# One image tower kernel: a rotated schedule with two query and key buffers, later loads, and its second and third stages in one block

### What does this kernel compute?

```python
def tok(x, w1, ..., w12, alpha, gamma):        # x (16, 512, 64, 2), heads of D = 8
    ecg, pcg = x[..., 0], x[..., 1]
    ecg_out = attn(ecg@w4, pcg@w5, pcg@w6) + alpha * attn(ecg@w1, ecg@w2, ecg@w3)
    pcg_out = attn(pcg@w10, ecg@w11, ecg@w12) + gamma * attn(pcg@w7, pcg@w8, pcg@w9)
    return concatenate([ecg_out, pcg_out], -1)  # attn: softmax(q k^T / sqrt(8)) v

def mix(x, We1, be1, We2, be2, Wk1, bk1, Wk2, bk2):
    embs = relu(x @ We1 + be1) @ We2 + be2      # 128 -> 256 -> 128
    kq = relu(x @ Wk1 + bk1) @ Wk2 + bk2
    K, Q = kq[..., :64], kq[..., 64:]
    return softmax(Q @ K^T) @ embs

def ffn(x, Wr, W1, b1, W2, b2):                 # E = 8 experts, F = 512, C = 1024
    x_flat = x.reshape(8192, 128)
    probs = softmax(x_flat @ Wr, axis=0)        # over all tokens
    vals, idx = top_k(probs.T, 1024)            # each expert's tokens
    h = gelu(x_flat[idx] @ W1 + b1)
    out = vals[..., None] * (h @ W2 + b2)
    return zeros_like(x_flat).at[idx].add(out)

h = tok(x, ...)
h = h + mix(layernorm(h), ...)
h = h + ffn(layernorm(h), ...)
```

### What was edited?

Five things are done.

- `q_st` and `k_st` get two buffers, by parity of the image; a stack step waits for the second pass of the image two back instead of one back. The loop's body holds two turns.
- The step lists of all engines and the PSUM banks are replaced by others. The two lists of TensorE differ by a rotation of the turn, and in the order of steps within it.
- The tables of stage two (the largest, `iota`, is 1024 KB) and the weights of the first two experts are loaded behind the AUG of the last image, instead of ahead of the row store of the first.
- Stages two and three are one block. The digits of the ranks are worked out in three parts, experts (0), (1, 2) and (3 to 7), instead of two; half of the high one-hots of group 1 comes ahead of the first list. GpSimd waits for the row stores ahead of the first gather and for the stores of h ahead of the first scatter. The gather of the last tile is issued behind the scatter of tile 11 instead of behind that of tile 10.
- TensorE multiplies the identity with 256 float32 columns of ones, 2 or 3 times ahead of each search step and some times between the search and the first list; nothing reads the result.

```diff
     "pe": """
-A_K@2 P2.2@1 P2.1@1 A_Q@2 M_XNT P2.3@1 M_HIDK.0 M_HIDK.1 P2.4@1 M_HIDE.1 P2.6@1 M_HIDE.0 P2.5@1
-M_KQ P2.7@1 M_ROW@-1 M_E.1 M_LG@-1 M_E.0 M_S1.0 M_LGT@-1 P1.4@2 P1.6@2 PV.0@1 P1.0@2 P1.2@2
-M_S1.1 PV.1@1 P1.3@2 M_TR.2 P1.5@2 V@2 P1.1@2 DEN@1 P1.7@2 M_TR.3 M_TR.1 M_TR.0 DEN_T@1 OT.1@1
-OT.0@1 NM@2 M_PV P2.0@2
+P2.1@1 P2.6@1 M_HIDK.1 M_HIDK.0 M_HIDE.1 M_HIDE.0 M_KQ P2.3@1 P2.5@1 M_ROW@-1 M_E.0 M_E.1
+M_LG@-1 P1.6@2 P2.4@1 M_LGT@-1 M_S1.0 P2.7@1 P1.0@2 M_S1.1 P1.2@2 P1.5@2 PV.0@1 P1.3@2 P1.4@2
+PV.1@1 P1.1@2 P1.7@2 M_TR.3 V@2 DEN@1 M_TR.0 OT.0@1 DEN_T@1 NM@2 OT.1@1 M_TR.2 M_TR.1 A_K@3
+P2.0@2 P2.2@2 M_PV M_XNT@1 A_Q@3
 """,
...
     "sp": """
-STORE_ROW@-2 LOAD_X@3 STORE_H@-1 AUG@2
+STORE_H@-2 STORE_ROW@-2 AUG@1 LOAD_X@3
 """,
...
-        q_st = sb("q_st", [P, 2, L], BF16)
-        k_st = sb("k_st", [P, 2, L], BF16)
+        q_st = sb("q_st", [P, 2, 2, L], BF16)
+        k_st = sb("k_st", [P, 2, 2, L], BF16)
...
         LOOP_FIRST, LOOP_END = 2 - OFF_MIN, B - OFF_MAX - 1
+        LOOP_END -= (LOOP_END - LOOP_FIRST) % 2
...
+        now = {"off": 0, "second": 0}
+
+        def buf(t):
+
+            return (t if isinstance(t, int) else LOOP_FIRST + now["off"] + now["second"]) % 2
...
-            with eng.Fori(LOOP_FIRST, LOOP_END) as i:
-                turn(i)
+            with eng.Fori(LOOP_FIRST, LOOP_END, 2) as i:
+                for second in range(2):
+                    now["second"] = second
+                    turn(i + second)
...
+            def aug(t, k):
+
+                sp.wait_ge(nmT_ok, after("NM_CP", t))
+                sp.sem_inc(sp_waits, 1)
+                sp.dma_start(q_st[MAX_ROW:MAX_ROW + 6, buf(t), :, :]
+                             .rearrange("r p (c q) -> r (p c) q", q=P),
+                             nm_T[:, :]).then_inc(aug_in, 16)
+                if isinstance(t, int) and t == B - 1:
+                    load_later_parts()
...
             def store_row(m, k):
-                if isinstance(m, int) and m == 0:
-                    load_later_parts()
...
-                if exists(t):
-
-                    pool.wait_ge(s_full, linear(full_count, per_turn["S"], "P2", LAST_P2, t, 1))
+                if exists(t, 2):
+
+                    pool.wait_ge(s_full, linear(full_count, per_turn["S"], "P2", LAST_P2, t, 2))
                     own_wait()
-                dst = q_st[:, k, :] if k < 2 else k_st[:, k - 2, :]
+                dst = (q_st if k < 2 else k_st)[:, buf(t), k % 2, :]
                 nc.gpsimd.tensor_tensor(dst, rest[:, k, :], part2[:, k, :], ALU.add)\
...
+        def high_half(dve, g, half):
+
+            if g >= 2 and half == 0:
+                dve.wait_ge(idx_ps, g - 1)
+            at = slice(half * CB // 2, (half + 1) * CB // 2)
+            for i, e in enumerate(GROUPS[g]):
+                nc.vector.tensor_tensor(
+                    hot_hi[g % 2][:, i, :, at], iota[:, :, at],
+                    one_column(hi_b, e, HI, at), ALU.is_equal).then_inc(hot_ok, 1)
...
-            digits(placed[:, 0, :], slice(0, CB), range(0, 1))
+            digits(range(0, 1))
             low_hots(dve, 0)
             high_hots(dve, 0)
-            digits(placed[:, 1:E, :], slice(CB, L), range(1, E))
+            digits(range(1, 3))
             low_hots(dve, 1)
+            high_half(dve, 1, 0)
             list_out(dve, 0)
-
-        @block.tensor
-        def _(pe):
+            high_half(dve, 1, 1)
+            digits(range(3, E))
+
+        def select_pe(pe):
+            def keep_warm(n, width=L // 2):
+
+                for _ in range(n):
+                    nc.tensor.matmul(t_ps[0][:, 0:width], ident[:, :], ones[:, 0:width],
+                                     start=True, stop=True)
+
             pe.wait_ge(ones_ok, 3)
             pe.wait_ge(sel_in, N_SEL)
...
             for i in range(N_STEPS):
+                keep_warm(2 if i < 2 else 3)
                 pe.wait_ge(count_ok, 2 * i + 2)
                 pe.wait_ge(sign_ok, i + 1)
                 nc.tensor.matmul(m_ps[0][:, 0:3], group[:, :], count[:, :], start=True, stop=True)\
                     .then_inc(sums_ok, 1)
+            keep_warm(3)
             pe.wait_ge(rank_st, 3)
             nc.tensor.matmul(m_ps[0][:, 34:35], before[:, :], scan[:, 0, L - 1:L],
                              start=True, stop=True).then_inc(offs_ps, 1)
@@ -1501,21 +1512,17 @@
             pe.wait_ge(rank_st, 4)
             nc.tensor.matmul(m_ps[1][:, 34:35], before[:, :], scan[:, 1, L - 1:L],
                              start=False, stop=True).then_inc(offs_ps, 1)
+            keep_warm(2)
             pe.wait_ge(place_ok, 5)
             for c in range(NC):
                 last = nc.tensor.transpose(m_ps[1][:, c * P:(c + 1) * P],
                                            place[:, c * P:(c + 1) * P], ident[:, :])
             last.then_inc(placeT_ps, 1)
+            keep_warm(5)
 
             list_sums(pe, 0)
-
-        second_block.close()
-
-
-
-
-        own.pop().close()
-        own.append(own[0])
+            list_sums(pe, 1)
...
 
+            select_pool(pool)
+            pool.wait_ge(row_out, 16 * B)
             for n in range(4):
                 gather(n)
+            pool.wait_ge(h2_out, 16 * B)
             for n in range(TILES):
                 if n % NT == 0 and n > 0:
 
@@ -1594,8 +1604,10 @@
                 scatter(n)
                 if n == 0:
                     gather(4)
-                if n + 5 < TILES:
+                if n + 5 < TILES - 1:
                     gather(n + 5)
+                if n == TILES - 5:
+                    gather(TILES - 1)
...
-            high_hots(dve, 1)
+            select_dve(dve)
             list_out(dve, 1)
...
-            list_sums(pe, 1)
+            select_pe(pe)
             turn(0)
```

More of the change, by code:

```diff
@@ L60 @@
     "pe": """
-A_K@2 P2.2@1 P2.1@1 A_Q@2 M_XNT P2.3@1 M_HIDK.0 M_HIDK.1 P2.4@1 M_HIDE.1 P2.6@1 M_HIDE.0 P2.5@1
-M_KQ P2.7@1 M_ROW@-1 M_E.1 M_LG@-1 M_E.0 M_S1.0 M_LGT@-1 P1.4@2 P1.6@2 PV.0@1 P1.0@2 P1.2@2
-M_S1.1 PV.1@1 P1.3@2 M_TR.2 P1.5@2 V@2 P1.1@2 DEN@1 P1.7@2 M_TR.3 M_TR.1 M_TR.0 DEN_T@1 OT.1@1
-OT.0@1 NM@2 M_PV P2.0@2
+P2.1@1 P2.6@1 M_HIDK.1 M_HIDK.0 M_HIDE.1 M_HIDE.0 M_KQ P2.3@1 P2.5@1 M_ROW@-1 M_E.0 M_E.1
+M_LG@-1 P1.6@2 P2.4@1 M_LGT@-1 M_S1.0 P2.7@1 P1.0@2 M_S1.1 P1.2@2 P1.5@2 PV.0@1 P1.3@2 P1.4@2
+PV.1@1 P1.1@2 P1.7@2 M_TR.3 V@2 DEN@1 M_TR.0 OT.0@1 DEN_T@1 NM@2 OT.1@1 M_TR.2 M_TR.1 A_K@3
+P2.0@2 P2.2@2 M_PV M_XNT@1 A_Q@3
 """,
     "act": """
[L67 to L70, removed]
+EXP.7 M_EXP.2@-1 M_EXP.1@-1 M_EXP.3@-1 M_EXP.0@-1 PV_CP.0 PV_CP.1 M_TR_CP.3@-1 V_CP.0@1 V_CP.1@1
+DEN_CP M_TR_CP.0@-1 NM_CP@1 M_TR_CP.2@-1 M_TR_CP.1@-1 PART1.3@2 PART1.2@2 PART2.3@2 EXP.0@1
+EXP.2@1 PART2.2@2 M_XNT_CP PART1.0@2 PART1.1@2 EXP.6@1 M_HIDK_R.1 M_HIDK_R.0 EXP.1@1 M_HIDE_R.1
+M_HIDE_R.0 PART2.0@2 EXP.3@1 M_ROW_CP@-1 EXP.5@1 M_LG_CP@-1 PART2.1@2 EXP.4@1
 """,
     "dve": """
-REST.2@2 REST.1@2 M_STAT2@-1 M_XN2@-1 REST.0@2 M_KT M_QT M_E_B.1 M_E_B.0 M_MAX.0 MAX.6@2 M_MAX.2
-M_LGT_CP@-1 MAX.4@2 M_MAX.3 MAX.0@2 M_MAX.1 MAX.2@2 MAX.3@2 MAX.5@2 MAX.1@2 MAX.7@2 SPLIT@2
-RDEN@1 NORM.1@1 NORM.0@1 ADD.1@1 ADD.0@1 M_STAT@1 M_H2 M_XN@1 REST.3@3
+M_STAT2@-1 REST.0@2 REST.1@2 M_XN2@-1 M_KT M_QT M_E_B.0 M_E_B.1 MAX.6@2 M_LGT_CP@-1 M_MAX.2
+MAX.0@2 M_MAX.1 M_MAX.3 MAX.2@2 MAX.5@2 M_MAX.0 MAX.3@2 MAX.4@2 MAX.1@2 MAX.7@2 SPLIT@2 RDEN@1
+NORM.0@1 NORM.1@1 ADD.0@1 ADD.1@1 M_STAT@1 REST.3@3 REST.2@3 M_XN@1 M_H2
 """,
     "pool": """
-SUM.2@1 M_HRES STACK.3@2 STACK.2@2 STACK.0@2 SUM.1@1 STACK.1@2 SUM.3@1 M_RSTD@1 SUM.0@2 M_RSTD2
+STACK.2@1 STACK.0@1 SUM.2 STACK.1@1 SUM.1 SUM.3 M_HRES@-1 M_RSTD STACK.3@2 SUM.0@1 M_RSTD2@-1
 """,
     "sp": """
-STORE_ROW@-2 LOAD_X@3 STORE_H@-1 AUG@2
+STORE_H@-2 STORE_ROW@-2 AUG@1 LOAD_X@3
 """,
@@ L86 @@
 BANK_TEXT = """
[L87 to L90, removed]
+A_K=3,2 A_Q=2,1 DEN=1 DEN_T=3 M_E.0=2 M_E.1=3 M_HIDE.0=3 M_HIDE.1=2 M_HIDK.0=0 M_HIDK.1=3 M_KQ=1
+M_LG=0 M_LGT=0 M_PV=0 M_ROW=0 M_S1.0=1,2 M_S1.1=3,0 M_TR.0=2 M_TR.1=1 M_TR.2=0 M_TR.3=3 M_XNT=3
+NM=1 OT.0=0 OT.1=2 P1.0=5 P1.1=4 P1.2=4 P1.3=4 P1.4=5 P1.5=5 P1.6=4 P1.7=5 P2.0=4 P2.1=5 P2.2=5
+P2.3=4 P2.4=5 P2.5=5 P2.6=4 P2.7=4 PV.0=2 PV.1=0 V=2,0
 """
@@ L353, in build @@
                                  for name, _ in BANKS) for pool_of in ("S", "ONE")}
-        now = {"off": 0}
+        now = {"off": 0, "second": 0}
+        def buf(t):
+            return (t if isinstance(t, int) else LOOP_FIRST + now["off"] + now["second"]) % 2
         def linear(table, n, name, k, t, back):
@@ L485, in load_x @@
                     load_rest()
[L487 to L499, removed]
             def load_later_parts():
@@ L511, in load_later_parts, with store_h @@
                     load_expert(sp, e, e)
+            def aug(t, k):
[6 more added lines that the diff above has]
+                    load_later_parts()
+            def store_h(m, k):
+                sp.wait_ge(h2_ok, after("M_H2", m) * NC)
+                sp.sem_inc(sp_waits, 1)
```

(49 more changed lines are left out.)

### What did one profiled run look like?

One profiled execution on the slowest core, in us unless ns is written; L12 is line 12 of the kernel. 1 busy time (PEld: TensorE's weight loads), 2 busy tenths in 40 slices (PEclk: granted clock), 3 DMA queues, 4 the chain that ended last, 5 costly groups with the idle time before them and its releaser, 6 DMA issues. The chain is left out here.

```text
span 933.8 us, 14662 instructions
## 1 busy us (share of the span) xinstructions
PE 771.4 (83%) x4432; PEld 441.0 (47%) x4432; DVE 573.3 (61%) x1285; ACT 472.1 (51%) x787; POOL 513.2 (55%) x377
## 2 busy tenths in 40 slices
PE   4489998999999999999999999973226999998750
PEld 1134553554544545545535534552126677765540
DVE  4366885887888787878878878543776533322110
ACT  3546755657667567567477475431221532352330
POOL 2547547357466475484583575300003678888875
PEclk9699999999999999999999999976555877899785
DMA  1000022100100100101101100001000244344332
GB/s 49 12 12 12 1 83 71 39 24 16 39 22 15 38 17 21 38 0 38 38 0 38 40 12 28 16 27 34 0 0 21 37 73 66 68 69 94 43 33 27
DMA packets 48410, 30.62 MB, mean 33 GB/s; under 512 B 10348, under 2 KB 43884, under 8 KB 48236
## 3 DMA queue, kind: packets, MB, share of 16 engines
q1 hardware_dynamic: 37100, 21.37, 8.3%
q0 software_dynamic: 11264, 8.66, 6.9%
HBM read 15.98 MB, written 13.83 MB: 32 GB/s over the span
## 5 line engine op out<-in xcount | busy, mean ns | idle before, releaser
L765 DVE TENSOR_REDUCE nmax<-scores 128x2 f32<-128x1024 f32 x128 | 151.4, 1218 | 19.3 <-PE scores L1035 17.8
L677 ACT ACTIVATE pT<-scores 128x1024 f32<-128x1024 f32 x128 | 129.7, 1037 | 62.3 <-PE scores L1052 61.1
L584 POOL TENSOR_TENSOR p_sum<-p_sum,pT 128x1024 f32<-128x1024 f32 x64 | 150.9, 2358 | 6.4 <-POOL p_sum L584 5.7
L1575 POOL DMA_INDIRECT out<-y,idx x64 | 103.9, 1623 | 26.9 <-issue 18.3
L592 POOL TENSOR_SCALAR rstd<-var 128x4 f32<-128x4 f32 x32 | 6.2, 193 | 192.4 <-DVE var L822 192.4
L1567 POOL DMA_INDIRECT g_sb<-table_scratch,idx x64 | 63.9, 999 | 87.1 <-issue 85.0
L575 POOL TENSOR_TENSOR p_sum<-pT 128x1024 f32<-128x1024 f32 x32 | 75.3, 2352 | 57.2 <-ACT pT L677 56.0
L1617 ACT ACTIVATE hT<-scores,b 128x512 f32<-128x512 f32 x64 | 43.3, 687 | 99.3 <-PE scores L1693 99.3
L1703 PE MATMUL tmisc<-w,hT 128*128 128x128 f32 x512 | 65.5, 290 | 14.3 <-ACT hT L1617 14.3
L1703 PEld LDWEIGHTS tmisc<-w,hT 128*128 128x128 f32 x512 | 62.4, 203 | 18.8 <-ACT hT L1617 18.8
L827 DVE TENSOR_SCALAR row<-h,mv,rstd 128x128 f32<-128x128 f32 x64 | 50.7, 851 | 30.1 <-POOL rstd L595 18.6
(11 more groups left out here) (188 smaller groups left out, 1543.3 us busy)
## 6 DMA issues: line engine op xcount, KB each, us to landing
table_scratch<-row SPq DMA_DIRECT2D x16, 272.0 KB, 2.4
xT<-in_x SPq DMA_DIRECT2D x16, 256.0 KB, 2.7
out<-h SPq DMA_DIRECT2D x16, 256.0 KB, 2.7
w<-in_w SPq DMA_DIRECT2D x16, 256.0 KB, 3.5
iota_sb<-in_iota SPq DMA_DIRECT2D x1, 1024.0 KB
g_sb<-table_scratch,idx POOLq DMA_INDIRECT x64, 2.5
out<-y,idx POOLq DMA_INDIRECT x64, 3.3
logits_scratch<-lgT SPq DMA_DIRECT2D x15, 64.0 KB, 2.0
```

The source lines that it names most:

```text
L584: nc.gpsimd.tensor_tensor(p_sum[:, 2 * p:2 * p + 2, :], p_sum[:, 2 * p:2 * p + 2, :], pT[:, kc, 2 * p:2 * p + 2, :], ALU.add).then_inc(sum ...
L677: nc.scalar.activation(pT[:, kc, 2 * p:2 * p + 2, :], s_ps[BANKS["P2", k][0] - 4][:, :, :], ACT.Exp, scale=SC_T).then_inc(p_ok, 1)
L765: nc.vector.tensor_reduce(nmax[:, at:at + 2], s_ps[BANKS["P1", k][0] - 4][:, :, :], AX.X, ALU.max, negate=True).then_inc(max_ok, 1)
L1575: nc.gpsimd.indirect_dma_start(out=out_rows, out_offset=bass.IndirectOffsetOnAxis(ap=idx[:, n // NT, n % NT, j:j + 1], axis=0), in_=y[n % ...
```

### How fast was the old version?

| what | before |
|---|---|
| median of 3 runs | 939.32 us (939.07 to 940.18) |
| the profiled execution's own time | 935.88 us |
| its span | 933.8 us |
| TensorE busy | 771.4 us (83%) |
| VectorE, ScalarE, GpSimd busy | 573.3, 472.1, 513.2 us |
| table and image work (stage one) | 0 to about 646 us |
| search and the first list (stage two) | 646 to 712 us |
| experts (stage three) | 712 to 933.8 us |

### What was predicted before the run?

TensorE was taken to bound the loop, the chain through search and lists the middle, GpSimd the end; 9 + 2 + 3.5 + 2 + 3, about 19 us, less 1 for overlaps, brings 939.3 to 921 us, range 906 to 935.

### Did it help?

The kernel now needs 3.5% less time.

The kernel after takes 906.17 us (905.27 to 907.61, 4 runs) against 939.20 us before (938.65 to 940.18, 4 runs): ratio 0.9649, 95% interval 0.9632 to 0.9665. The profiled execution took 905.82 us, its span 904.0 us.

The account below looks back on a forecast made before the run.

Parts of the forecast that it names:

- At most 3.2% is left there, the ceiling is 18 us: Loop: TensorE is busy 251.73 of 260 us, so over some 560 us of full turns at most 18 us can go.
- The loop term: Loop of stage one: half of the 18 us ceiling is gained, 9 us, with the later loads inside that sum.
- Two buffers take away the wait of the stack steps: Loop: two buffers end the stack steps' wait for the last second-pass scores; counted within the 9 us.
- The search, forecast at 2 us: Search: filler fits TensorE's 2.08 us gap; if the clock rises, the summing product shortens perhaps 0.15 us in 15 steps.
- The second list, forecast at 3.5 us: Between the stages: with fewer digits ahead and half the high one-hots earlier, the second list follows at once, 3.5 us.
- A warm TensorE at the first tile, forecast at 2 us: First expert tile: hidden products took 5.65 us, later ones 3.45; a warm TensorE gives back some 2 us.
- The tail, forecast at 3 us: Near the end: GpSimd waits 3.38 us for a scatter; the last gather now fills that, 3 us.
- The forecast way to a slower kernel: New order stalls TensorE 1 us more in 16 turns, half-clock filler adds 8 us: 955 us; slower with chance 0.09.

### Why was the prediction right in its range and short in its size?

The forecast was 921 us, 906 to 935, and faster; measured are 906.17 us. The direction was right. That the time lies in the range, by 0.17 us, is luck: two of the four executions (905.27 and 905.82 us) lie below the range, and the mechanism of the largest part was not the one forecast. The kernel became faster by 33.0 us in the timed runs, and by 29.8 us between the two profiled spans, where each part can be placed.

**The main cause is stage one: 21.8 of the 29.8 us by its last row store, and there the new step order on two buffers.** A loop turn (the work on one image) fell from 36.18 to 35.06 us. Neither part does it alone: the second buffer, with two turns in the loop's body, made the old kernel slower (944.9 against 938.8 us, turn 36.98 us), and the new order in the nearest form that runs on one buffer took 989.2 us (turn 40.89 us, TensorE waiting 2.4 us in each for the stack steps, in which GpSimd writes the next queries and keys). Order and buffers together give about 1.1 us in each turn. The order means the lists of all engines and the PSUM banks; no run separates TensorE's list from the rest.

**"At most 3.2% is left there, the ceiling is 18 us": the reasoning of this step failed.** It took TensorE's busy time in the loop as fixed work, and only its idle time as what could go, of which it counted half. Over five turns with the same number of products the idle time fell from 6.04 to 3.53 us (0.50 us a turn, near the half), but the busy time fell too, from 174.87 to 171.77 us (0.62 us a turn). The figure of 18 us was not passed: the stretch that it bounds gained 17.7 us.

The runs point to one cause of the shorter busy time: the bfloat16 score products stand in 8 runs a turn instead of 13. With five of the pairs pulled apart again, and nothing else changed, busy time rose by 0.80 us a turn and the kernel to 932.0 us; in one stretch without waits the same nine steps took 7.07 instead of 6.55 us for two more runs. A part of the 26 us of that kernel is waits (0.95 us a turn, most of it for the transfer of the maxima into the queries, which had not landed). The way back is less clear: in the old kernel, 9 runs instead of 13 took only 0.19 us a turn off the busy time, added 1.55 us of waits, and made it slower (956.4 against 938.6 us). So a border between score products and others has a price, 0.26 us in the clean stretch, but how much of the 0.62 us it explains is not settled; fewer waits can be a part of it. What happens at a border inside TensorE no run here shows. The Trainium skill says in "TensorE: Matmul & The Clock Gate", under "Step-by-step: what each phase is for", that weight loads are pulled ahead of running products where the row groups don't conflict or where the load goes to the background weight buffer. Each score product uses 64 rows and most products around the scores 128 (the projections and the second attention's scores use 64), so conflicting row groups are one possible reason; no run here tests it.

**The loop term, 9 us with the later loads in it, was mis-sized: it measured 17.7 us from the first to the last transfer of maxima (AUG, one an image).** Some 12.7 us are the shorter turns, more of it busy time that was not counted than idle time that was. The other 5 us are read from one turn of 41.0 us among turns of 35.9 in the kernel before, in which the row store stood behind the table loads in SyncE's list; the old lists with late loads alone were not run. In the new list the loads had to move: put back to their old place they make the new kernel 919.3 us, 13.1 us slower, since the transfer of the maxima now stands behind them too and TensorE waits 11.0 us for it.

**The drain of stage one was left out of the sum and gave 4.3 us.** About 2 us of it are read in the last image: two halves of the second attention's scores shared a PSUM bank, and the second waited 1.53 us for an exponential of the first; the new banks are apart. The rest was not traced to one cause.

**"Two buffers take away the wait of the stack steps": true, and worth nothing by itself.** GpSimd did wait 1.18 us in each turn for the last second-pass scores, but TensorE never waited for GpSimd there. Without this wait a stack step falls into VectorE's row step (four instructions that write the normalised rows), which then takes 4.29 instead of 3.43 us, and TensorE waits 0.8 us a turn more for it, which is all of the 0.80 us by which the turn is longer. The row step takes 1.12 us where GpSimd stands still, 1.95 us beside a stack step of 1.16 us, 3.43 us beside a sum of 2.35 us, and 4.29 us beside both. The Trainium skill, "SBUF — State Buffer", section "SBUF: two separate sides", says that VectorE and GpSimd share a pair of ports, and that a GpSimd instruction and a VectorE instruction in a two-port mode block each other, the first one holding the pair to its end. The traces agree: a single row instruction of 0.33 us takes up to 2.39 us in the kernel before, about the length of a GpSimd sum (2.36 us). That the collision is the cause is read from timelines; it was not undone in a run of its own.

**The search, forecast at 2 us, gave 2.0 us.** Filler (products whose result nothing reads) fits into TensorE's gap, and the granted clock rose from 0.50 to 0.91. The small sum takes 0.38 instead of 0.59 us, 0.2 us in most steps, less what late filler costs in the first steps at half clock. Without filler the kernel took 908.8 us, 2.6 us more, 1.95 of it ahead of the lists.

**The second list, forecast at 3.5 us, gave 3.5 us.** Its products follow those of the first without a gap (16.65 us for all 128).

**A warm TensorE at the first tile, forecast at 2 us, gave 0.3 us.** That step missed. It took for granted that the clock lasts through the lists. It fell to 0.56 in them, although TensorE was busy with small bfloat16 products for 16.85 of 17 us, and the first tile's hidden products took 5.39 us against 5.65. The filler itself does something for them: without it they took 6.17 us.

**The tail, forecast at 3 us, gave about 2.5 us.** The last gather fills one of two waits for a scatter; GpSimd's idle time for scatters fell from 5.3 to 2.6 us.

The forecast way to a slower kernel, an order that stalls TensorE, did not come with the lists as they are, but is real: small changes to TensorE's list alone brought the new kernel from 906.2 to 932.0 us and the old one from 938.6 to 956.4 us.

### What carries over to other kernels?

Busy time of a saturated engine is not fixed work: count how often its stream changes the kind of product, and measure the same products in both arrangements, with the waits beside them, since a grouping that brings waits can cost more than it saves. A wait off the critical path is worth what its buffer lets you reorder, and taking it away alone can move work into a collision; change the buffers, the lists of all engines and the places of the transfers together. Read the distances between the equal steps of a loop one by one, since a single long one names its cause, here a batch of loads ahead of a store in one issuing list.

### What did the runs show of the hardware?

- The clock did not stay up while TensorE was busy with small products. It was granted at 0.98 in the search from 640 to 660 us with filler (busy 14.60 of 20 us) and at 0.56 in the lists (busy 16.85 of 17 us). The lists took 16.65 us with filler ahead of them and without, where the clock was 0.50, so the higher clock ahead of them gave them nothing.
- With the new order on one buffer, TensorE waited 2.4 and then 1.1 us in each turn; the granted clock fell to 0.92 over five turns, and the busy time of the same products rose by 8% (185.00 us against 171.77 at a clock of 1.00).
- Two turns in the loop body saved little. In the kernel before, a turn of the hardware loop took 36.18 us and one written out 35.9; after, the turns of a pair take 35.3 and 34.8 us by the AUG, and those written out behind the loop 34.8 to 35.0. By these, as an estimate, a passage of the loop's end costs 0.3 us before, once in each turn, and 0.4 to 0.5 us after, once in two turns.
